# A graph network's recurrent step: the gates of the next-to-last leg placed earlier in the last leg

## What was changed

For steps 1, 2 and 3 the gates of leg 5 stand ahead of piece 4 of leg 6 instead of piece 6. VectorE and ScalarE do units 0 to 2 in front of the chain of leg 5, instead of 0 to 4, and units 3 and 4 come in between its operations. The diff:

```diff
 GATES_AT = 6
+
+GATES_AT_END = 4
...
         EARLY = 8
+
+        BEFORE_GATES = 3
...
-                            if b > 0 and e == GATES_AT:
+                            if b > 0 and e == (GATES_AT_END if b == LEGS - 1 and not last else GATES_AT):
                                 gates(t, b - 1)
...
                     expand(t, b, BY_ACT[1])
                     if b == LEGS - 1 and not last:
-                        for u in range(5):
+                        for u in range(BEFORE_GATES):
                             high_part(t + 1, u)
...
                     expand(t, b, BY_ACT[2])
                     if before[0]:
                         candidate(*before)
+                    if b == LEGS - 1 and not last:
+                        for u in range(BEFORE_GATES, 5):
+                            high_part(t + 1, u)
...
                     else:
-                        both(t + 1, range(5))
+                        both(t + 1, range(BEFORE_GATES))
                         before_tanh(t, b - 1)
+                        message(t + 1, 3)
+                        less_cand(t, b - 1)
+                        message(t + 1, 4)
+                        low_part(t + 1, 3)
+                        times_z(t, b - 1)
                         message(t + 1, 5)
+                        low_part(t + 1, 4)
+                        new_h(t, b - 1)
                         message(t + 1, 6)
                         low_part(t + 1, 5)
-                        less_cand(t, b - 1)
                         message(t + 1, 7)
                         low_part(t + 1, 6)
-                        times_z(t, b - 1)
                         low_part(t + 1, 7)
-                        new_h(t, b - 1)
                         both(t + 1, range(EARLY, EARLY + 2))
```

## What the kernel has to compute

```python
def step(h, _):
    messages = h[col] @ W_msg.T + b_msg
    agg = jax.ops.segment_sum(messages, row, num_segments=num_nodes)
    gi = agg @ W_ih.T + b_ih
    gh = h @ W_hh.T + b_hh
    i_r, i_z, i_n = jnp.split(gi, 3, axis=-1)
    h_r, h_z, h_n = jnp.split(gh, 3, axis=-1)
    r = jax.nn.sigmoid(i_r + h_r)
    z = jax.nn.sigmoid(i_z + h_z)
    n = jnp.tanh(i_n + r * h_n)
    h_new = (1.0 - z) * n + z * h
    return (h_new, None)
h, _ = jax.lax.scan(step, x, None, length=NUM_STEPS)
...
x = _layernorm(x + h)
```

## Where the time went without the edit

| | |
|---|---|
| median of 3 runs | 702.73 us (701.65, 702.73, 703.63) |
| the profiled execution | 700.98 us, of which its span is 699.0 us |
| busy: TensorE, VectorE, ScalarE, GpSimd | 91%, 55%, 46%, 37% of the span |
| mean granted clock of TensorE | 0.971 of 2.4 GHz |

### One profiled run, no edit

How to read it: one execution, slowest core, us unless ns; L and a number is a source line. 1 busy time by engine, 2 the same in 40 slices (tenths; PEclk the granted TensorE clock), 3 DMA queues, 4 the chain that set the end, 5 groups by cost and what they waited for, 6 DMA issues and landing times.

```text
span 699.0 us, 8918 instructions
## 1 busy us (share of the span) xinstructions
PE 633.2 (91%) x3065; PEld 476.3 (68%) x3065; DVE 383.1 (55%) x1043; ACT 324.0 (46%) x557; POOL 261.3 (37%) x348
## 2 busy tenths in 40 slices
PE   3569888888899999999999999989999989999992
PEld 3445555555585587788778877867888868778861
DVE  4699999999966742332642223561332453244446
ACT  3446666666643443444444334433443443344342
POOL 6000000000012056566446655535676536556610
PEclk9579999999999999999999999999999999999997
DMA  5023333333300000000000000000000000000002
GB/s 162 23 59 83 83 87 89 87 87 87 86 25 0 0 1 1 0 1 0 1 1 1 0 1 0 1 0 1 1 0 1 1 0 1 1 0 1 0 21 74
DMA packets 37710, 18.71 MB, mean 27 GB/s; under 512 B 4588, under 2 KB 37482, under 8 KB 37662
## 3 DMA queue, kind: packets, MB, share of 16 engines
q1 hardware_dynamic: 35304, 16.70, 9.2%
q0 software_dynamic: 416, 0.83, 0.4%
q10 hardware_dynamic: 1942, 0.55, 0.3%
HBM read 2.96 MB, written 1.60 MB: 7 GB/s over the span
## 4 chain that ended last, share of the span: by engine, by line
PE 66%; DVE 28%; ACT 3%; issue 2%; DMA 1%; POOL 0%; DVEq 0%; ACTq 0%
PE PS L665 37%; DVE hot_row L1083 15%; PE PS L645 8%; PE PS L646 8%; DVE hot_key L1078 6%; PE PS L653 4%; PE PS L652 4%; PE PS L516 3%; PE PS L588 2%; ACT ring L872 1%; DVE parts L970 1%; DVE hT L1127 1%; DVE pre_n L1123 1%; DVE pre_n L1111 1%; ACT cand L865 1%
## 5 line engine op out<-in xcount | busy, mean ns | idle before, releaser
L480 POOL CAST ring<-A 128x896 fp32r<-128x896 uint8 (+4 forms) x324 | 249.9, 810 | 399.3 <-PE PS L665 207.9
L665 PE MATMUL PS<-ring,parts 128*128 128x448 f32 x1372 | 301.4, 374 | 1.9 <-ACT ring L872 1.9
L665 PEld LDWEIGHTS PS<-ring,parts 128*128 128x128 f32 x1372 | 254.3, 188 | 31.2 <-issue 11.8
L1111 DVE SCALAR_TENSOR_TENSOR pre_n<-PS,small,gate_r 128x448 f32<-128x448 f32 x35 | 23.9, 683 | 232.9 <-PE PS L653 232.7
L1083 DVE TENSOR_SCALAR hot_row<-iota_row,rowT,valT 128x132 bf16<-128x132 bf16 x492 | 119.3, 314 | 0.0
L872 ACT ACTIVATE ring<-A 128x896 fp32r<-128x896 uint8 (+4 forms) x144 | 106.1, 776 | 0.1
L579 PE MATMUL PS<-hot_row,hot_key 128*128 128x132 bf16 x588 | 72.7, 237 | 25.9 <-DVE hot_row L1083 25.3
L579 PEld LDWEIGHTS PS<-hot_row,hot_key 128*128 128x128 bf16 x588 | 45.8, 132 | 72.1 <-ACT stage L815 47.5
L855 ACT ACTIVATE gate_r<-PS,small 128x448 f32<-128x448 f32 x35 | 22.2, 634 | 155.4 <-PE PS L646 155.4
L588 PE MATMUL PS<-spread,parts 128*128 128x448 f32 x294 | 83.8, 396 | 0.0
L826 ACT ACTIVATE spread<-A 128x1056 fp32r<-128x1056 uint8 (+1 forms) x75 | 70.3, 943 | 2.5 <-DMA A<-stage 2.5
(11 more groups left out here) (113 smaller groups left out, 437.0 us busy)
## 6 DMA issues: line engine op xcount, KB each, us to landing
A<-stage SPq DMA_DIRECT2D x200, 66.0 KB, 2.5
y<-in_x SPq DMA_DIRECT2D x4, 384.0 KB, 5.0
out<-y SPq DMA_DIRECT2D x4, 192.0 KB, 2.4
out<-y SPq DMA_DIRECT2D x3, 256.0 KB, 2.3
w_raw<-in_L_gnn_W_ih ACTq DMA_DIRECT2D x1, 192.0 KB, 3.8
w_raw<-in_L_gnn_W_hh ACTq DMA_DIRECT2D x1, 192.0 KB, 5.3
w_raw<-in_L_gnn_W_msg ACTq DMA_DIRECT2D x1, 64.0 KB, 2.1
bmsg<-in_L_gnn_b_msg ACTq DMA_DIRECT2D x1, 64.0 KB, 4.8
```

The source lines that it names most:

```text
L480: last = nc.gpsimd.tensor_copy(to, data)
L665: mm = pe.matmul(PS[:, AGG_BANKS[(t * LEGS + b) % 2], 0:LW], parts[:, k, part, :], ring[:, SLOT_OF[at_piece] % SLOTS, k % 2, :], start=(k ...
```

## On the chip

Run time went down by 1.5%.

The changed kernel takes 692.21 us (median of 6 runs, 691.55 to 692.53) against 703.14 of the kernel before in the same comparison (6 runs, 701.65 to 703.82): a ratio of 0.9847, 95% interval 0.9834 to 0.9861. The forecast was 694.3 with a range of 692.3 to 698.2, so the time lies 0.09 us under its lower end. The gain is 10.9 us where 8.4 were forecast. The profiled execution of the changed kernel is one of 692.21 us (span 690.3, granted clock 0.973), so that between the two profiled executions there are 8.77 us.

A forecast was written before the change was run, and what follows sets the result against it. TensorE, busy 91%, bounds the kernel. Profiled: 700.98 - 3 x 2.15 + 0.6 - 1.70 = 693.4 us, 7.55 gained; median 693.4 or 695.2 by where another clock fall lies, so 694.3, range 692.3 to 698.2.

The forecast's parts named there:

- The cover: TensorE's messages 5 and 6 in the last leg: units 3 and 4, now later on VectorE, still arrive in time; cost nothing.
- The chain: VectorE's operations from the tanh to the new h: 5.11 us, between 3.64 and 7.16, new h at 346.10.
- The copy of leg 6: ScalarE's copy at the last leg's end, needed by leg 6's gates: a wait of 0.2 a step, 0.6 in all.
- The late copy: Rival at leg 6's gates: copy late by 0.91 each step, clock gives back half on average; 698.2 us, chance 0.12.
- The idle time: TensorE's wait for the new h before message 8, in three steps: 2.15 us each, all gone.
- The clock: TensorE's granted clock falls to 0.50 after step 2's wait; the fall costs 1.70 us and goes with the wait.
- the second fall: Possible further clock fall in the median run, worth 1.70: median 693.4 if at these waits, 695.2 if elsewhere.
- The give-back at message 10: Rival in the next leg: message 10 waits for leg 6's new h, eating the gain; 700.6 us, chance 0.05.
- the slower rival: GpSimd's casts lie over the whole chain, delaying leg 6's gates 0.81 a step; about 706 us, chance 0.05.

The follow-up runs named there:

- the half without it: The kernel before with only leg 5's gates moved ahead of piece 4, VectorE and ScalarE in the old order: 710.45 us against 701.8, ratio 1.013.
- filled kernel: The kernel before plus three matmuls nobody reads in TensorE's wait for the new h: 699.5 us against 701.8, ratio 0.9969.
- the third time of the changed kernel: The changed kernel with nothing altered, run again beside two kernels with an edited cast order: 692.35 us (691.65 to 692.47).

## Afterwards

### Why the prediction was right, and where it was off

The mechanism was right: new h is there before the pieces end, the three waits are gone, and with them the fall of the clock. Single terms were off, and the time came out 0.09 below the range. *The cover* held: messages 3 to 7 of the changed kernel do not wait for VectorE. It is the earlier place of the gates that makes it hold: with the order alone, message 5 waited 1.06. And it is the order on the other engines that brings new h in time: the half without it was 8.7 us slower than the kernel before.

*The chain.* Behind the tanh it was forecast at 5.11 us, between 3.64 and 7.16; it took 345.49 - (340.61 + 0.67) = 4.21. The tanh's row:

```profile
340.61 0.67 ACT L869 ACTIVATE cand<-pre_n,small 128x448 f32<-128x448 f32 x1 [0.88 <-DVE pre_n L1121]
```

I had put line 1123 under the cast (1.35); it came just ahead of it and took 0.62, and it was the cast that grew, to 1.36 from 0.94. The trace agrees here with the rule that the prediction quotes from the Trainium skill (SBUF — State Buffer, Who interferes with whom). The prediction said that no row of the kernel before shows who started first. For line 1123 the rows do: the cast started at 346.15, line 1123 at 346.31, so there too the later one grew, from 0.62 to 1.35. Low part 4 took 0.82 instead of 1.15. New h itself, put before the casts at 0.76, met one and took 1.35. These errors cancel in part, which was luck: the seven durations make 4.68, where 5.11 was forecast, and overlaps of the rows take off the other 0.47.

*The copy of leg 6.* The 0.2 a step that I allowed for it did not come; the margin shrank from 0.58 to 0.17 instead. The late copy as a rival is thereby out in this kernel, though only just: with the gates one piece later ScalarE has no slack left.

*The idle time*, the largest term, was mis-sized: 2.15 a step by the bracket in the row, 2.40 by the difference of starts. A matmul's end overlaps the next one's start in these rows (345.24 + 2.88 = 348.12, next start 347.96), so an idle time counted from an end is some 0.16 short of what a removed wait gives back; the other 0.09 lies between message 8 and the first piece. Three times 0.25 is 0.75 us; without it the time would lie within the range. With the 0.6 not lost at the copy, that is 1.35 on top of 7.55, or 8.9, against the 8.77 between the profiled executions.

*The clock* was right for the profiled execution: one fall, gone. For the median I had left open whether its 1.75 us over the profiled run were another fall, and gave half. The filled kernel shows that falls behind these waits account for the scatter and for 2.3 us of the median there; the idle time is then 699.5 - 692.35 = 7.15, about three times 2.40, by the third time of the changed kernel, which ran on the same chip as the filled one. In the comparison of the result, 10.93 - 7.15 = 3.78 us is a little over two falls of 1.70. With the second fall counted whole the forecast would have been 693.4, and less the 1.35 it is 692.05, against 692.21 measured. How often the clock fell in a run that was not profiled, no record shows; it is an estimate from the times.

*The give-back at message 10 and the slower rival* did not show: message 10 at 359.04 has no wait, and the chain met two casts, not an unbroken row of them.

### What to carry to other kernels

A wait of the busiest engine at a fixed place can be worth more than its idle time in the profile: here 2.40 us for 2.15 by the difference of starts, and 1.70 more where the clock fell behind it. To see the clock's part by itself, fill the wait with work that nobody reads and take the time that this wins. Moving work earlier on one engine pays only if what the other engines do in front of its results is reordered with it; the half alone can be slower than no change at all. And a short wait that is left need not be worth its length.

### What the runs showed of the hardware that was not expected

TensorE's dense stream of fp32r matmuls has two paces at the same granted clock of 1.00: 14.43 and 14.62 us for a leg with the same instructions, held for all middle legs of a step. In one run of the changed kernel step 1 had the slower pace with no edit at all, so what sets the pace stays open. After an idle time of 2.15 us the clock fell at one of three places in the profiled run (0.50 behind step 2; 1.00 from 350 to 362 and from 571.7 to 580 us), after 3.06 us at three of three. After 1.06 us, in the kernel with the order alone, it fell at none; the stretch around its wait in step 2:

```profile
452.00:462.00 10.00, 9.35 (x48) 7.58 (x49) 8.27 (x18) 6.38 (x12) 5.07 (x5) 1.00 0.00 0
```
